# Cross attention's mask added by VectorE, half value products, and the last batch's order

## What was changed

- Cross attention, second half: the two mask matmuls of each pair of banks go. VectorE adds `mT` to the pair in place (128x1024, new semaphore `x_masked`), and ScalarE's exponential waits for that. The mask of the 26 tail keys stays with TensorE. VectorE's order becomes, per group, two additions, then the `ktail` casts (group 0) or the copy of the previous group's sums; the next batch's statistics stand behind the copy in group 1, the moments in group 2.
- Between the attentions, from batch 1 on: `up` of tiles 0 and 1 both ahead of the turning of the rows, `down` of tile 0 behind it. In batch 0 both gaps' warming matmuls come ahead of it.
- Self attention: the warming matmul of a step has 256 columns instead of 512. The value products are split into two halves of 256 queries, one behind each half step, except where no next group's scores are left.
- Last batch: three more weight slots in `px` (`WMORE`), all eight loads issued early with the stores of the batch before between them; the output store of batch 2 behind the load of the last tile; one group placed ahead of tile 0, the others behind tiles 1, 5 and 9.

```
+def w_slot(n):
+    i = n - NT * (B - 1)
+    if i < 0:
+        return n % WSLOTS
+    return (*range(WSLOTS, WSLOTS + WMORE), *range(WSLOTS))[i % (WSLOTS + WMORE)]
+def w_free(n):
+    return max([m + 1 for m in range(n) if w_slot(m) == w_slot(n)], default=0)
...
-                if n >= WSLOTS:
-                    sp.wait_ge(k["y_part"], n - WSLOTS + 1)
+                if w_free(n):
+                    sp.wait_ge(k["y_part"], w_free(n))
...
-                    if p and i == OUT_AFTER:
+                    if p and i == (OUT_AFTER if p < B - 1 else NT - 1):
...
-                    for i in range(WSLOTS):
+                    for i in range(YG):
                         load_expert(B - 1, i)
-                for g in range((NT - WSLOTS) // YG, NG):
-                    keep_y(p, g)
+                    keep_y(p, NG - 2)
+                    for i in range(YG, WSLOTS + WMORE):
+                        load_expert(B - 1, i)
+                    keep_y(p, NG - 1)
...
-                        act.wait_ge(k["x_s2"], 2 * G * n + 2 * g + i + 1)
+                        act.wait_ge(k["x_masked"], 2 * G * n + 2 * g + i + 1)
...
+                for g in range(G):
+                    for i in range(2):
+                        dve.wait_ge(k["x_s2"], 2 * G * n + 2 * g + i + 1)
+                        a = PAIRS[i][0]
+                        dve.tensor_tensor(banks[:, a:a + 2, :], banks[:, a:a + 2, :],
+                                          mT[:].unsqueeze(1).to_broadcast([P, 2, S]), ALU.add).then_inc(k["x_masked"], 1)
+                    if g == 0:
...
+                            dve.tensor_copy(ktail[blk(hh), :, BLK * hh:BLK * hh + KT0],
+                                            kbd[blk(hh), :, hh, P:KC]).then_inc(k["x_ktail"], 1)
+                    else:
+                        copy_sums(g - 1)
+                    if n + 1 < B and g == 1:
+                        dve.wait_ge(k["x_loaded"], 16 * (n + 2))
+                        ln_stats(0, xin)
+                    elif n + 1 < B and g == 2:
+                        ln_moments(0)
+                copy_sums(G - 1)
...
-                        for q in range(2):
-                            pe.matmul(bank[pair[q]], eye_b[:], mT[:], start=True, stop=False, skip_group_check=True)
...
+                    up(p, 0)
+                    up(p, 1)
                 turn_rows(2, n, hat3, 0)
-                experts(p, "w4")
+                if p >= 0:
+                    down(p, 0)
...
-                        keep_warm(1, 4)
+                        keep_warm(1, 4, S // 2)
...
+                            if g * T + c and ga < G:
+                                sums_of(g * T + c - 1, i * S // 2, (i + 1) * S // 2)
                             if c == T - 1 and i == 0 and g + 1 < G:
                                 q2(g + 1)
-                            if g * T + c and i == (ga >= G or c == T - 1):
...
-                                sums_of(g * T + c - 1)
+                            if g * T + c and ga >= G and i:
+                                sums_of(g * T + c - 1, 0, S)
...
             place_tokens(0)
-            place_tokens(1)
             for i in range(NT):
                 up(B - 1, i)
                 if i:
                     down(B - 1, i - 1)
-                if i in (YG - 2, 2 * YG - 2):
-                    place_tokens(i // YG + 2)
+                if i in PLACES_BEHIND:
+                    place_tokens(i // YG + 1)
```

More of the change, by code:

```diff
@@ L202, in y_bank, with w_loads @@
     return Y_BANKS[(g - GROUPS_BEFORE_F) % 2] if p == B - 1 or p == B - 2 and g >= GROUPS_BEFORE_F else Y_BANKS[0]
+def w_slot(n):
[3 more added lines that the diff above has]
+    return (*range(WSLOTS, WSLOTS + WMORE), *range(WSLOTS))[i % (WSLOTS + WMORE)]
+def w_loads(n):
+    return sum(w_slot(m) == w_slot(n) for m in range(n + 1))
+def w_free(n):
+    return max([m + 1 for m in range(n) if w_slot(m) == w_slot(n)], default=0)
 def rank_bank(p):
@@ L383, in build @@
         xs_in = [sem(f"xs_in{i}") for i in range(NG)]
-        w_in = [sem(f"w_in{i}") for i in range(WSLOTS)]
+        w_in = [sem(f"w_in{i}") for i in range(WSLOTS + WMORE)]
         b2_in = [sem(f"b2_in{i}") for i in range(2)]
@@ L401, in build, with weights @@
         X_HEAD_BANKS = (4, 1, 2, 3)
+        def weights(n, first, last):
+            i = w_slot(n)
+            if i < WSLOTS:
+                return wp[:, i, first:last]
+            first, last = [S + WP * (i - WSLOTS) + c for c in (first, last)]
+            return px[:].rearrange("p i h s -> p (i h s)")[:, first:last]
         def a_scores(t):
@@ L524, in _ @@
                         load_expert(p, i)
-                for i in range(WSLOTS, NT):
+                ahead = WSLOTS if p < B - 1 else WSLOTS + WMORE
+                for i in range(ahead, NT):
                     load_expert(p, i)
-                    done = i - WSLOTS + 1
+                    done = i - ahead + 1
                     if done % YG == 0:
@@ L538, in _ @@
                     sp.wait_ge(k["g_eid"], B)
-                    for i in range(WSLOTS):
+                    for i in range(YG):
                         load_expert(B - 1, i)
-                for g in range((NT - WSLOTS) // YG, NG):
-                    keep_y(p, g)
+                    keep_y(p, NG - 2)
[3 more added lines that the diff above has]
+                else:
+                    for g in range((NT - ahead) // YG, NG):
+                        keep_y(p, g)
             sp.wait_ge(k["out_ready"], B)
@@ L1343, in _, with keep_warm @@
             pe.wait_ge(k["front_loaded"], 16 * N_FRONT_LOADS)
-            def keep_warm(n, i):
+            def keep_warm(n, i, width=S):
                 for _ in range(n):
-                    pe.matmul(bank[i], eye_r[:], sel_r[:, 0].rearrange("p g q -> p (g q)"), start=True, stop=True)
+                    pe.matmul(bank[i][:, 0:width], eye_r[:], sel_r[:, 0].rearrange("p g q -> p (g q)")[:, 0:width],
+                              start=True, stop=True)
             def turn_tokens(p, groups):
@@ L1385, in down @@
                     ins = pe.matmul(dst, hT[:, n % 2, c * P:(c + 1) * P],
[L1386 removed]
+                                    weights(n, FF + c * D, FF + (c + 1) * D), start=(c == 0), stop=(c == FC - 1))
                 ins.then_inc(k["y_part"], 1)
@@ L1638, in cross @@
                         for q in range(2):
-                            ins = pe.matmul(bank[pair[q]], kbd[:, g, 2 * i + q, 0:P], q2st[:, g, :], start=False,
-                                            stop=True, skip_group_check=True)
+                            ins = pe.matmul(bank[pair[q]], kbd[:, g, 2 * i + q, 0:P], q2st[:, g, :], start=True, stop=True)
                         ins.then_inc(k["x_s2"], 1)
@@ L1722, in s2, with sums_of @@
                     ins.then_inc(k["f_s2"], 1)
-                def sums_of(m):
+                def sums_of(m, first, last):
                     g, c = divmod(m, T)
-                    pe.wait_ge(k["f_exp"], NEXP * b + 2 * (m + 1))
-                    if c == 0 and g:
-                        pe.wait_ge(k["f_ot"], (G - 1) * b + g)
+                    if first == 0:
+                        if m == 0:
+                            pe.wait_ge(k["f_v"], b + 1)
+                        pe.wait_ge(k["f_exp"], NEXP * b + 2 * (m + 1))
+                        if c == 0 and g:
+                            pe.wait_ge(k["f_ot"], (G - 1) * b + g)
                     for hh in range(HG):
-                        ins = pe.matmul(bank[3][blk(hh), :], vf[:, c, HG * g + hh, :], px[:, c % 2, hh, :],
-                                        start=(c == 0), stop=(c == T - 1), skip_group_check=True)
-                    ins.then_inc(k["f_av"], 1)
+                        ins = pe.matmul(bank[3][blk(hh), first:last], vf[:, c, HG * g + hh, :], px[:, c % 2, hh, first:last],
+                                        start=(c == 0 and first == 0), stop=(c == T - 1), skip_group_check=True)
+                    if last == S:
+                        ins.then_inc(k["f_av"], 1)
                 pe.wait_ge(k["f_st"], (2 * G - 1) * b + 1)
```

50 lines of the change are left out of this document (24 added, 26 removed).

## What the kernel has to compute

```
x = x + causal_attention(layernorm(x))                 # one head of width 128
x = x + cross_attention(layernorm(x), ctx, mask)       # 16 heads, 154 keys, keys masked out by mask == 0
x = x + block(layernorm(x))
# block: 16-head self attention with rotary positions over 512 keys, layernorm,
#        gate, top 2 of 8 experts (gelu MLP 128 -> 512 -> 128), weighted sum, layernorm
```

```
scores = einsum('bhqd,bhkd->bhqk', query, key) * scale
scores = where(mask == 0, -inf, scores)
out = einsum('bhqk,bhkd->bhqd', softmax(scores), value)
```

## The kernel as it stood

| | us |
|---|---|
| median of 3 runs | 735.01 |
| lowest and highest | 733.05, 737.16 |
| profiled execution, its own time | 731.61 |
| its span | 729.8 |

### Its profile

One profiled execution on the slowest core, in us unless ns is written; L12 is line 12 of the kernel. 1 busy time (PEld: TensorE's weight loads), 2 busy tenths in 40 slices (PEclk: granted clock), 3 DMA queues, 4 the chain that ended last, 5 costly groups with the idle time before them and its releaser, 6 DMA issues.

```text
span 729.8 us, 10620 instructions
## 1 busy us (share of the span) xinstructions
PE 639.2 (88%) x3790; PEld 390.5 (54%) x3798; DVE 456.0 (62%) x1119; ACT 344.2 (47%) x617; POOL 120.7 (17%) x121
## 2 busy tenths in 40 slices
PE   4899899998898999999898999999889999887940
PEld 2564454346655753368636643388447533476840
DVE  4673688737934678458826678677436777378303
ACT  0405027773044457765244567763444566542520
POOL 5100100001041100001224200030406000220414
PEclk9999999999989999999999999999999998998985
DMA  6300000001043540003252630021345500036841
GB/s 196 112 0 1 1 0 1 1 1 36 1 149 97 156 135 1 1 1 114 68 169 67 179 98 1 1 57 50 101 144 160 160 0 1 30 96 194 280 109 43
DMA packets 45084, 54.95 MB, mean 75 GB/s; under 512 B 4347, under 2 KB 35433, under 8 KB 45033
## 3 DMA queue, kind: packets, MB, share of 16 engines
q1 hardware_dynamic: 43240, 50.61, 23.8%
q0 software_dynamic: 1792, 3.67, 1.6%
HBM read 46.73 MB, written 7.54 MB: 74 GB/s over the span
## 4 chain that ended last, share of the span: by engine, by line
PE 61%; DVE 22%; issue 6%; ACT 4%; POOL 3%; DMA 2%; SPq 1%; POOLq 0%; ACTq 0%; DVEq 0%
PE banks L1730 9%; PE banks L1371 5%; PE banks L1720 5%; PE banks L1385 5%; PE banks L1699 4%; DVE nm L1203 3%; DVE nm L1139 3%; PE banks L1348 3%; PE banks L1681 3%; PE banks L1622 2%; PE banks L1620 2%; DVE hat L893 2%; PE banks L1639 2%; POOL rstd L566 2%; PE banks L1633 2%
## 5 line engine op out<-in xcount | busy, mean ns | idle before, releaser
L1203 DVE TENSOR_REDUCE nm<-banks 128x1 fp32r<-128x512 f32 x256 | 160.3, 683 | 41.5 <-PE banks L1699 40.4
L846 ACT ACTIVATE px<-banks 128x1024 f32<-128x1024 f32 x128 | 126.4, 1023 | 47.1 <-PE banks L1720 46.7
L674 ACT ACTIVATE hT<-banks,wp 128x128 f32<-128x128 f32 x240 | 68.3, 370 | 78.2 <-PE banks L1371 78.1
L566 POOL TENSOR_TENSOR rstd<-ve,misc 128x4 f32<-128x4 f32 x19 | 19.5, 1027 | 457.9 <-DVE ve L887 457.9
L1699 PE MATMUL banks<-kst,qst 32*128 32x512 f32 x256 | 84.3, 499 | 1.6 <-ACT kst L819 0.8
L1730 PE MATMUL banks<-px,vf 128*32 128x512 f32 x512 | 73.4, 647 | 4.8 <-ACT ot L852 3.1
L1371 PE MATMUL banks<-xT,wp 128*128 128x128 f32 x480 | 69.6, 292 | 7.9 <-DMA wp<-in_experts 4.8
L1371 PEld LDWEIGHTS banks<-xT,wp 128*128 128x128 f32 x480 | 63.0, 203 | 15.3 <-issue 9.7
L1385 PE MATMUL banks<-wp,hT 128*128 128x128 f32 x480 | 67.2, 285 | 2.2 <-ACT hT L674 2.1
L1385 PEld LDWEIGHTS banks<-wp,hT 128*128 128x128 f32 x480 | 62.0, 201 | 3.8 <-ACT hT L674 2.6
L1720 PE MATMUL banks<-q2st,kst 32*128 32x512 f32 x256 | 59.3, 513 | 0.0
(11 more groups left out here) (273 smaller groups left out, 988.9 us busy)
## 6 DMA issues: line engine op xcount, KB each, us to landing
wp<-in_experts SPq DMA_DIRECT2D x60, 514.0 KB, 4.7
b2r<-in_L_ffn_b SPq DMA_DIRECT2D x60, 64.0 KB, 4.3
expert_rows<-xs SPq DMA_DIRECT2D x12, 256.0 KB, 5.2
xs<-expert_tokens SPq DMA_DIRECT2D x9, 256.0 KB, 3.0
msk<-in_mask SPq DMA_DIRECT2D x4, 308.0 KB, 3.0
xin<-in_x SPq DMA_DIRECT2D x4, 256.0 KB, 2.9
ot<-in_const_sel SPq DMA_DIRECT2D x1, 1024.0 KB, 5.3
out<-yg SPq DMA_DIRECT2D x4, 256.0 KB, 2.3
```

The lines of the kernel that those rows point to most:

```text
L566: pool.tensor_tensor(rstd[:, n, :], ve[:, n, :], exponent, ALU.pow).then_inc(k[f"ln_rstd{n}"], 1)
L674: ins = act.activation(hT[:, n % 2, c * P:(c + 1) * P], bank[h_bank(p, i)][:, c * P:(c + 1) * P], ACT.Gelu, bias=wp[:, n % WSLOTS, 2 * FF ...
L846: act.activation(px[:, c % 2, 2 * i:2 * i + 2, :], banks[:, 4 + 2 * i:6 + 2 * i, :], ACT.Exp, scale=SCALE_H).then_inc(k["f_exp"], 1)
L1203: dve.tensor_reduce(nm[:, t, g, BLK * hh:BLK * hh + 1], bank[s1_bank(g, t, i)], AX.X, ALU.max, negate=True).then_inc(k["f_max"], 1)
```

## Expected

TensorE (61% of the chain) and VectorE (22%) bound the kernel, weight supply the last batch. Terms 9.9 - 3.8 - 10.6 - 1.2 = -5.7 us gave 729.3 us on the median; own range 723 to 736, 8-in-10 range 717 to 742.

## On the chip

Faster: a run takes 1.2% less time than it did.

The changed kernel takes 724.7 us (median of 5 runs, 721.6 to 727.6); the kernel before took 733.1 us beside it. The ratio is 0.988, with a 95% interval of 0.983 to 0.992: faster by 1.2%. In the profiled execution the span is 719.8 us, where it was 729.8 us. The forecast was 5.7 us less; the spans differ by 10.0 us, the medians by 8.3.

A forecast was written before the change was run, and what follows sets the result against it.

The forecast's parts named there:

- Mask on VectorE: Cross attention: additions of 1.22 us each and a longer chain lose 2.0, 0.8, 2.0 and 1.1 us in batches 0 to 3.
- the late tail: Cross attention, batch 0: the tail's scores start at 61.3 instead of 58.81, 2.5 us late, behind mask additions and key casts.
- TensorE's rest: Cross attention: 2.7 us without work before the tail lowers the clock in some batches, partly covered by VectorE; 1 us a batch.
- The cross attention term: Cross attention's second half, order on VectorE and low clock together: +9.9 us, ends 0 and +16.
- Tile 1 early: Between the attentions, batches 1 to 3: tile 1's up fills a wait and keeps the clock high; -3.8 us, ends 0 and -6.
- Self attention: Half value products and half warming: step 2.62 us, half 0.57, group 10.95; 14 us gained, -10.6 after added low clocks.
- two more low clocks: Self attention: less warming at changes of group brings two more low-clock episodes, 3.4 us charged against the gain.
- Last batch: Last batch's experts: tile 13's load still behind a bias row, fetch 4.5 us later, TensorE's rest unchanged; -1.2 us.
- The first rival: Attention stages: less warming and the new rest let the clock fall more often, 737.8 or 744 us; 15%.
- The second rival: Self attention gains nothing, bound by the ring of three banks or VectorE's maxima; 740 us; 10%.
- the third: Self attention: a half value product costs as much as a whole, step 3.15 us, 759 us; 5%.
- The fourth: Cross attention costs only 0 to +4, or the last batch's weights flow and return 6 to 8 us; 719 to 723; 20%.

The follow-up runs named there:

- experiment 2: Changed kernel with six warming matmuls of 512 columns a batch in TensorE's rest ahead of the tail's scores: 713.0 us, ratio 0.973.
- experiment 12: Changed kernel with mask back on TensorE, last batch's bias rows behind the weights and batch 2's last results stored sooner: 703.0 us, ratio 0.963.
- experiment 8: Kernel of experiment 2 with the next batch's statistics and moments moved behind the tail keys' casts: 712.6 us, ratio 0.976.
- experiment 6: Changed kernel with the order of tiles 0 and 1 between the attentions, and batch 0's warming matmuls, as before: 726.4 us, ratio 0.997.
- experiment 3: Changed kernel with whole value products again in self attention, half-width warming kept: 744.9 us, ratio 1.007.
- experiment 5: Kernel before the change with only the loop's warming matmuls narrowed from 512 to 256 columns: 735.5 us, ratio 1.002.
- experiment 4: Changed kernel with the loop's warming matmuls at 512 columns again, value products still in halves: 732.7 us, ratio 0.999.
- experiment 1: Changed kernel with the mask back on TensorE and VectorE's old order in cross attention: 718.4 us, ratio 0.970.
- Experiments 7: Changed kernel with the bias rows of tiles 12 to 14 issued behind their weights in the last batch: 720.9 us, ratio 0.986.
- experiment 10: Kernel of experiment 9 with batch 2's last results stored sooner, ahead of the weights of tiles 4 to 7: 708.4 us, ratio 0.973.
- experiment 9: Changed kernel with warming in TensorE's rest, statistics and moments behind the tail keys' casts, last batch's bias rows behind weights: 711.6 us, ratio 0.975.

## Looking back

### Why the prediction was right, step by step

The median, 724.7 us, lies within the forecast's own range of 723 to 736, and the sign was right. But two terms were off by 4 and 9 us, on opposite sides. That they cancelled in part is luck.

- **Mask on VectorE: laid out 5.9 us of order, found about 5.** The addition's 1.22 us, the late tail and the chain came as laid out; batches with a high clock throughout show it. Batch 3 of experiment 2 takes 21.0 us, 0.7 over the 20.3 before (laid out 1.1). Batch 1 of experiment 2 takes 21.9 us, 1.5 over the 20.4 of experiment 12's. Batch 0 of experiment 8, with the statistics moved, is 1.0 over before. With warming in the rest the whole stretch still takes 5.5 us more than before.
- **TensorE's rest: priced 1 us a batch, measured 8.5 us in all.** This term is mis-sized. The low clock came in all four batches, not "in some", and in batch 1 for 13.6 us, of which a part began ahead of the rest. VectorE doesn't cover it: the chain from score to addition to exponential to sum goes through TensorE twice a group, so its slow matmuls lie in it. The cross attention term becomes 5.5 + 8.5 = 14.0 (13.9 in the table, by rounding).
- **Tile 1 early: -3.8 laid out, -4.2 found.** The size was right, the step partly. The forecast let the whole 2 us of order count in batches 1 and 2; experiment 6 shows 0.05 us in batch 2 where the clock stays high.
- **Self attention: step and half right to 0.01 us, a group 0.16 us longer than laid out; the sum -10.6 against -19.7.** Without the clock it was 14 us laid out and is about 13, an estimate: 2.8 us a batch for the split (experiment 3), 0.1 to 0.2 a batch for the narrowing beside whole products, and 0.9 in batch 2 ahead of the loop (experiment 5). The 4.85 us of experiment 4 hold beside halves and can't be added to the 2.8. The rest, some 7 us, is the clock, and here the forecast had its sign wrong: two more low clocks were charged, 3.4 us, and instead all five inside the loops went. Batch 3 alone, with three of them, had 79.8 us before and has 74.9 in experiment 5, where its loop has none. The forecast read the earlier trace rows as a low clock "with TensorE at work the whole time". But that row shows a window in which the clock was low already. In the one ahead of it, and in the 2 us ahead of each of the five, TensorE had been busy 1.35 to 1.80 us:

```profile
588.00:590.00 2.00, 1.80 (x13) 1.22 (x10) 1.71 (x3) 1.57 (x3) 0.00 (x0) 1.00 0.00 0
```

  The gap at a change of group comes from the whole product, which the split takes away, and in no trace with halves did a low clock begin at a change of group. That less warming is dear was seen beside whole products only, in single traces (experiments 3 and 5). Halves don't protect the start of the loop, where two traces lost the clock for 23.9 us each (experiments 1 and 6). That the changed kernel's trace has no such stretch may be luck of that execution.
- **Last batch: -1.2 laid out, +0.5 found, and the reason right.** Tile 13's load still stands behind tile 12's bias row: issued 64.6 us behind the last sum's copy, where it had been 65.2, behind the store of the earlier trace rows (a gain of 0.7, laid out 1.2). The fetch starts 7.1 us later relative to it (laid out 4.5). The forecast also said "TensorE's rest behind it is the same"; it is 6.68 us, where it had been 3.78. Experiments 7 and 10 show that the late store of batch 2's results is the root of it, and 7.4 us were to be had.
- **The first rival** (the clock falls more often) came true by half: in every cross attention, and not inside the loops of this trace. For the kernel before, the trace of experiment 5 has it (six low clocks inside the loops, where there were five), without a slower time clear of the noise. The second rival fell with the 19.7 us, the third with the half of 0.57 us. The fourth fell for the mask, and its last-batch half shows in experiment 10.

### What to carry to other kernels

Where an operation leaves the busiest engine, ask what that engine does in the meantime: here the low clock in and around the rest it got (8.5 us) cost more than the operation's new place (5.5). Weigh two edits of one loop together and not one by one, since narrower warming was worth next to nothing beside whole products and 4.85 us beside split ones. When a wait is removed, follow the queue to the next two; the edit that paid in the last batch was the early store of a result that had been ready for 9 us.

### What the runs showed that was not expected

- The low clock can last: 23.9 us in a loop where TensorE was busy the whole time (experiment 1), at 8.7 us for 23.9, a price of 0.36 us per us.
- The same code in the same place has the low clock in one trace and not in another, also in stages that the edit doesn't touch (experiments 1, 4 and 8). Whether the edit or the execution decides isn't shown: the kernel before, measured beside experiment 10, ran from 722.6 to 734.4 us without any edit. So a sum of gains read from single traces can miss: experiment 9 was laid out at 701 to 703 us and came at 711.6. The queue's two further waits kept 4.5 of the missing 9 us, and the 4 us of experiment 8 had not come in the first place.
- Six matmuls of 512 columns per batch whose result nobody reads gave 11 us by the ratios.
